# A vision block on one core: shift rows inside the feature tile, key sums turned into another bank, and a new order of the attention products

## Chip, cores and metric

The kernel runs on one core of a Trainium2 chip. The metric is the device time of one execution in microseconds (us), as the median of several runs.

## What is computed

Images are pooled to tokens; one layer of linear (feature-map) attention and one mixture-of-experts layer follow. Only the attention part bears on the change:

```python
h = tok(x, channel_weights)            # (64, 196, 192): 16x16 sum pooling, then 12 channels -> 192
q, k, v = split(layernorm(h) @ W_qkv)  # 12 heads of 16
def features(data, proj, is_query):    # proj: (44, 16)
    dash = (data / 2) @ proj.T
    diag = sum(data ** 2) / 8
    stab = max(dash, axis=-1) if is_query else max(dash)
    return (exp(dash - diag - stab) + 1e-4) / sqrt(44)
q1, k1 = features(q, proj, True), features(k, proj, False)
kv   = einsum('bhnm,bhnd->bhmd', k1, v)
z    = 1 / einsum('bhnm,bhm->bhn', q1, k1.sum(axis=2))
h    = h + (einsum('bhnm,bhmd->bhnd', q1, kv) * z[..., None]) @ W_proj + b_proj
h    = h + moe(layernorm(h))           # 8 experts, top 2
```

## The kernel before

It has four stages. (1) Pooling: the images stream in, VectorE and ScalarE pool them, and TensorE already turns the normalised 12-channel token rows into the feature tile `us` and forms the running maximum of the key products. (2) Attention, one image (196 tokens in two halves of 98) after another, 64 images. (3) The expert tiles. (4) The sum of both experts and the output. The change is in stage 2, with preparations in stage 1.

Since the tokens have only 12 channels, every product works from `us`: its 72 rows hold the 12 channels in six bf16 pieces, and its other rows up to 128 are zero. The weights `w72` hold the matching rows. Each engine runs its own list of instructions in order, written out by hand, and semaphores connect them; nothing reorders the work.

For one image b TensorE's `image` (L1475) issues:

- `front(b+1, 0)` (L1365): q and k of the next image's first half into bank `p_qk` (384 columns), its key products into `p_kd`, its query products into `p_qd`;
- `queries(b, s, 0)` (L1405): per 88 feature rows one product of `w72` with `us` and a second one, accumulated, of `ind3` with `sht`. `sht` holds the negated shift (maximum plus half square) of each token and head, in three bf16 pieces, 36 rows; `ind3` spreads a head's row over its 44 features. Six pairs per image, in three calls;
- `channel_keys` (L1416): the key sums, four f32 products of `u1s` with the weighted key features `ek` into `p_m`, and two of `u1s` with the constant column `epsc` for the 1e-4;
- `queries(b, s, 1)`, then `front(b+1, 1)`, which ends its key part with `turn_rows(b-1)` (L1396), four transposes of the last image's result;
- `key_channels` (L1430): three transposes of the key sums `kut` into `p_m`, then `queries(b, s, 2)`;
- `project(b-1)` (L1451): the output projection of the image before, four f32 products into `p_m`;
- `turn_shift(b+1)` (L1462): two small products that turn the next image's shift into `p_qd`;
- `attend(b)` (L1439): twelve f32 products of the query features with `kuw`, the key sums spread by head.

VectorE's `image` (L1195) runs in turn: sums of squares and query maximum of a half (L1140, L1145), the copy of the key sums (L1201, L1204), the other half's squares, `spread` (L1168, reads what `key_channels` wrote, gives `kuw`), the other maximum, the six small steps of `shift` (L1149, the last at L1166), `statistics` of the image before (L1186, after ScalarE's `rows`, L944), sometimes a part of the expert gate (`gate`, five parts per eight images, from image 8 on, its steps are recorded at L361 to L456), and last the reciprocal and scaling of the attention result (L1220, L1222), which wait for `attend`. ScalarE runs `tokens` (L926), the square and the exponentials of each half (L914, L916, L921), the query exponentials (L931), `turned` (L939, copies `turn_rows`' result to `ats`), `rows` (L944) and `shifted` (L950, copies the turned shift). GpSimd multiplies `ek` by its factor, once per half (`key_features`, L774), the second time only after the next image's last shift step; from image 13 on it also issues two scatters per image (three in the last three images), each of two indirect transfers (L469).

Two waits around the change: `project` waits for `kuw`, since both `key_channels` and `project` use bank `p_m`; and the first `front` of an image (L1384) waits with its query products for `shifted`, since both use `p_qd`:

```python
if not first:
    pe.wait_ge(kuw_done, 2 * b + 2)
    project(b - 1, 1 - s)
if more:
    turn_shift(b + 1)
attend(b, s)
```

## Time and profile before

| | us |
|---|---|
| median of three runs | 1689.2 |
| lowest, highest | 1687.95, 1704.36 |
| the profiled execution | 1702.46 |
| its span, first to last instruction | 1700.7 |
| TensorE busy | 1202.7 (71%) |
| VectorE busy | 1201.0 (71%) |
| ScalarE busy | 775.9 (46%) |
| GpSimd busy | 648.1 (38%) |

The trace was taken in the profiled execution; times in its rows count from the first instruction. A group of rows gives the operation with its output and inputs; "x8" means eight records in one row, and an f32 product has two records. The idle time in brackets stands with what ended it. PEld is TensorE's weight load, which runs beside its products.

### The profile page before, as it was taken

To read this page: it belongs to the slowest core of one execution; us is meant where nothing else is said; L and a number is where in the kernel's file an instruction comes from. 1 tells how busy PE (TensorE), PEld (TensorE's weight loads), DVE (VectorE), ACT (ScalarE), POOL (GpSimd) and SP (SyncE) were. 2 spreads that over 40 slices of the span, in tenths; PEclk is the share of its full clock that TensorE was granted. 3 is DMA by queue.
4 is the path that set the end of the run, shared out by engine and by line. 5 is a ranking of instruction groups with operands and counts; after the bars stand their busy time and mean duration, and the time that the engine had idled before them with its cause. 6 is when DMAs were issued, how large, how long until landed. Compare 5 with 4: busy or idle time off the path is not lost. (4 is left out here: it accounts for less than half of the span.)

```text
span 1700.7 us, 28706 instructions
## 1 busy us (share of the span) xinstructions
PE 1202.7 (71%) x8261; PEld 975.7 (57%) x8261; DVE 1201.0 (71%) x2668; ACT 775.9 (46%) x2097; POOL 648.1 (38%) x690
## 2 busy tenths in 40 slices
PE   0303234345789998989899898589999999999600
PEld 0203122133367776767677676478888888888500
DVE  5686868888656878787887888357655665555386
ACT  1423413332145554545545554257666666666400
POOL 5000000000022265666666565546566544444400
PEclk9999999999999999999999999899999999999955
DMA  9999989994000111111111111256677666666398
GB/s 381 425 427 397 397 340 350 382 416 162 1 1 12 50 53 33 35 35 35 33 35 34 32 38 31 66 166 202 202 218 239 192 186 187 178 178 180 114 335 332
DMA packets 150701, 302.36 MB, mean 178 GB/s; under 512 B 53021, under 2 KB 116835, under 8 KB 139875
## 3 DMA queue, kind: packets, MB, share of 16 engines
q1 hardware_dynamic: 100012, 244.46, 40.5%
q0 software_dynamic: 23280, 42.66, 7.5%
q10 hardware_dynamic: 27335, 14.36, 2.8%
q8 instruction: 32, 0.52, 0.1%
q14 instruction: 42, 0.34, 0.1%
HBM read 242.30 MB, written 58.88 MB: 177 GB/s over the span
## 5 line engine op out<-in xcount | busy, mean ns | idle before, releaser
L1810 POOL DMA_INDIRECT y_d<-work x224 | 217.1, 969 | 232.4 <-ACT work L1654 177.0
L1012 DVE TENSOR_REDUCE h<-h 128x14 f32<-128x3584 f32 x63 | 244.5, 3881 | 69.3 <-DMA h<-in_x_dram 69.3
L469 POOL DMA_INDIRECT slots_d<-h,work x256 | 247.5, 967 | 72.5 <-issue 64.1
L1622 PE MATMUL p_qt<-us,work 128*128 128x192 f32 x1344 | 231.8, 329 | 14.5 <-issue 14.5
L1622 PEld LDWEIGHTS p_qt<-us,work 128*128 128x128 f32 x1344 | 216.9, 190 | 28.0 <-issue 28.0
L837 ACT ACTIVATE h<-h 128x256 f32<-128x256 f32 x294 | 117.5, 400 | 239.8 <-DMA h<-in_x_dram 123.4
L774 POOL TENSOR_TENSOR work<-work 98x528 f32<-98x528 f32 x128 | 137.5, 1075 | 223.5 <-ACT work L921 173.2
L1727 DVE TENSOR_TENSOR xtr<-p_kd,xtr 128x512 fp32r<-128x512 f32 x112 | 71.7, 682 | 143.1 <-ACT xtr L1671 143.1
L1446 PE MATMUL p_qt<-kuw,work 128*98 128x104 f32 x1536 | 154.5, 258 | 0.0
L1446 PEld LDWEIGHTS p_qt<-kuw,work 128*98 128x98 f32 x1536 | 143.5, 167 | 5.0
L914 ACT ACTIVATE work<-p_qk 98x384 f32<-98x384 f32 x128 | 62.2, 486 | 125.9 <-PE p_qk L1372 125.8
L1661 ACT ACTIVATE work<-p_qk,work 128x512 f32<-128x512 f32 x56 | 38.6, 690 | 162.6 <-PE p_qk L1613 162.6
L1302 PE MATMUL p_qk<-gram,work 12*98 12x12 f32 x256 | 47.9, 317 | 89.9 <-DMA work<-pooled_d 89.9
L931 ACT ACTIVATE work<-p_qt 88x392 f32<-88x392 f32 x192 | 91.4, 490 | 37.1 <-PE p_qt L1412 37.1
L1302 PEld LDWEIGHTS p_qk<-gram,work 12*98 12x98 f32 x256 | 45.0, 279 | 101.0 <-issue 79.4
L1410 PE MATMUL p_qt<-us,w 128*88 (+1 forms) x384 | 85.1, 261 | 11.2 <-DVE work L1222 11.2
L1145 DVE TENSOR_REDUCE qm<-p_qd 98x12 f32<-98x528 f32 x128 | 89.1, 696 | 0.2 <-PE p_qd L1392 0.2
L916 ACT ACTIVATE work<-p_kd,kmx 98x528 f32<-98x528 f32 x128 | 89.0, 695 | 0.0
L595 POOL DMA_DIRECT2D work<-pooled_d x4 | 2.7, 675 | 219.8 <-DMA pooled_d<-h 176.8
L1654 ACT ACTIVATE work<-work 128x192 f32<-128x192 f32 x224 | 83.0, 444 | 5.3 <-DVE work L1756 5.3
L1140 DVE TENSOR_REDUCE ss<-work 98x24 f32<-98x384 f32 x128 | 70.4, 550 | 18.6 <-ACT work L914 18.3
L1456 PE MATMUL p_m<-wvp,ats 128*98 128x200 f32 x256 | 68.9, 351 | 17.9 <-ACT ats L939 11.2
(284 smaller groups left out, 2877.0 us busy)
## 6 DMA issues: line engine op xcount, KB each, us to landing
h<-in_x_dram SPq DMA_DIRECT2D x84, 1792.0 KB, 13.1
work<-slots_d SPq DMA_DIRECT2D x56, 400.0 KB, 3.6
work<-y_d SPq DMA_DIRECT2D x64, 294.0 KB
us<-in_L_ffn_W_dram SPq DMA_DIRECT2D x56, 288.0 KB
us<-in_L_ffn_W_dram SPq DMA_DIRECT2D x56, 192.0 KB
us<-in_L_ffn_W_dram SPq DMA_DIRECT2D x112, 96.0 KB
out_dram<-h ACTq DMA_DIRECT2D x32, 294.0 KB
work<-in_L_ffn_b_dram SPq DMA_DIRECT2D x56, 96.0 KB
```

Source lines behind the costliest of these rows:

```text
L469: pool.indirect_dma_start(out=slots_d[:, :], out_offset=bass.IndirectOffsetOnAxis(ap=hbi[:, k, n:n + 1], axis=0), in_=h2v[:, n, :], in_off ...
L774: pool.tensor_tensor(e, e, dk[:, s, t, :].unsqueeze(2).to_broadcast([HT, NH, M]), ALU.mult)\
L837: op = act.activation(part[:, j], part[:, j], ACT.Copy, accum_out=strips[:, r % RING, 3, j:j + 1])
L916: act.activation(ek[:, s, t, :].rearrange("p (g n) -> p g n", g=2), p_kd[0:HT, :, 0:HALF], ACT.Exp, bias=kmx[0:HT, 2:3]).then_inc(ek_done, 1)
L931: act.activation(eqt[0:PM, s, 2 * r:2 * r + 2, :], p_qt[0:PM, r % 2, 0:2 * TOK].rearrange("p (a t) -> p a t", a=2), ACT.Exp).then_inc(eq_d ...
L1012: dve.tensor_reduce(strips[:, r % RING, s, :], xt[:, s, :].rearrange("p (k j l) -> p j k l", k=PATCH, l=PATCH), AX.XY, ALU.add).then_inc(p ...
L1145: dve.tensor_reduce(qm[:, s, t, :].rearrange("p (g h) -> p g h", g=2), p_qd[0:HT, :, 0:HALF].rearrange("p g (h m) -> p g h m", m=M), AX.X, ...
L1302: pe.matmul(p_qk[0:HT, C * t:C * t + C], pcr[:, at + HT * t:at + HT * t + HT], gram[:, :], start=True, stop=True)
L1410: pe.matmul(p_qt[0:PM, r % 2, TOK * a:TOK * a + TOK], w72[:, CDQ + PM * p:CDQ + PM * p + PM], u, start=True, stop=False)
L1446: mm = pe.matmul(p_qt[0:HT, 1, col:col + WIN], eqt[:, s, p, HT * t:HT * t + HT], kuw[:, s, WIN * p:WIN * p + WIN], start=(p == 0), stop=(p ...
L1622: mm = pe.matmul(p_qt[:, q // 2, D * (q % 2):D * (q % 2) + D], hid[:, m, 128 * q:128 * q + 128], w2t[:, s, m, :], start=(m == 0), stop=(m ...
L1810: pool.indirect_dma_start(out=y_d[:, :], out_offset=bass.IndirectOffsetOnAxis(ap=ydst[:, s, q:q + 1], axis=0), in_=ys[:, s, q, :], in_offs ...
```

## The change

It consists of six edits.

1. The 36 shift rows go into the feature tile: `us` now has channel rows 0 to 63, the image's shift in rows 64 to 99 and the last eight channel rows in 100 to 107. `w72` gets a second set of query columns, in which rows 64 to 99 hold `ind3`. `queries` issues one product where it issued two. `sht` is gone. For this, the feature transposes of stage 1 (`channel_rows`) issue two products per half image instead of one, and the weights are placed by 15 small transfers instead of 6.
2. `ek` gets a constant 1e-4 column behind each half of its features (`EW` = 265), so that the key products give the 1e-4 sums too, and the `epsc` products go.
3. `key_channels` writes to columns 384 to 461 of `p_qk`, as three plain f32 products with 26 columns, instead of three transposes with 64 into `p_m`. It stands behind `queries(b, s, 2)` and waits for the second square of the image.
4. `project` no longer waits for `kuw`; `attend` stands ahead of `turn_shift`.
5. ScalarE copies `turned` ahead of the second key exponential.
6. GpSimd issues one scatter between the two multiplies of an image and the rest behind the second; its multiply addresses the features as two groups.

```diff
@@ tensor, queries
-                        pe.matmul(p_qt[0:PM, r % 2, TOK * a:TOK * a + TOK], w72[:, CDQ + PM * p:CDQ + PM * p + PM], u,
-                                  start=True, stop=False)
-                        mm = pe.matmul(p_qt[0:PM, r % 2, TOK * a:TOK * a + TOK], ind3[:, PM * p:PM * p + PM], sht[:, :],
-                                       start=False, stop=True)
+                        mm = pe.matmul(p_qt[0:PM, r % 2, TOK * a:TOK * a + TOK], w72[:, WC + PM * p:WC + PM * p + PM], u,
+                                       start=True, stop=True)
@@ channel_keys
-                            pe.matmul(p_m[UW * g:UW * g + UW, 0:HALF], u1s[:, s, t, g, :],
-                                      ek[:, s, t, HALF * g:HALF * g + HALF], start=(t == 0), stop=(t == 1))
-                    for t in range(2):
-                        mm = pe.matmul(p_m[0:2 * UW, HALF:HALF + 1], u1s[:, s, t, :, :].rearrange("p g c -> p (g c)"),
-                                       epsc[0:HT, 0:1], start=(t == 0), stop=(t == 1))
+                            mm = pe.matmul(p_m[UW * g:UW * g + UW, 0:EW], u1s[:, s, t, g, :],
+                                           ek[:, s, t, g, :], start=(t == 0), stop=(t == 1))
@@ key_channels
+                    rows = ident[0:2 * UW, 0:2 * UW].rearrange("p (g c) -> p g c", g=2)[:, :, 0:UC]
                     for a in range(3):
-                        mm = pe.transpose(p_m[0:PK, 2 * UW * a:2 * UW * (a + 1)], kut[:, a, :],
-                                          ident[0:2 * UW, 0:2 * UW])
+                        mm = pe.matmul(p_qk[0:PK, 2 * D + 2 * UC * a:2 * D + 2 * UC * (a + 1)], kut[:, a, :], rows,
+                                       start=True, stop=True)
@@ image
-                    key_channels(b)
                     pe.wait_ge(eq_done, 3 * b + 1)
                     queries(b, s, 2)
+                    if more:
+                        pe.wait_ge(sq_done, 2 * b + 4)
+                    key_channels(b)
                     if not first:
-                        pe.wait_ge(kuw_done, 2 * b + 2)
                         project(b - 1, 1 - s)
+                    attend(b, s)
                     if more:
                         turn_shift(b + 1)
-                    attend(b, s)
@@ tensor, channel_rows (stage 1)
-                            mm = pe.matmul(p_kd[0:K6, g % 2, HT * t:HT * t + HT],
-                                           uu[:, GG * g + t, :], identb[0:HT, 0:HT], start=True, stop=True)
+                            pe.matmul(p_kd[0:SH0, g % 2, HT * t:HT * t + HT],
+                                      uu[:, GG * g + t, 0:SH0], identb[0:HT, 0:HT], start=True, stop=True)
+                            mm = pe.matmul(p_kd[SH0:KS, g % 2, HT * t:HT * t + HT],
+                                           uu[:, GG * g + t, K6 - KS + SH0:K6], identb[0:HT, 0:HT],
+                                           start=True, stop=True)
@@ scalar, front and shifted
-                    act.activation(ek[:, s, t, :].rearrange("p (g n) -> p g n", g=2), p_kd[0:HT, :, 0:HALF],
-                                   ACT.Exp, bias=kmx[0:HT, 2:3]).then_inc(ek_done, 1)
                     if turn is not None:
                         turned(*turn)
+                    act.activation(ek[:, s, t, :, 0:HALF], p_kd[0:HT, :, 0:HALF],
+                                   ACT.Exp, bias=kmx[0:HT, 2:3]).then_inc(ek_done, 1)
...
-                    act.copy(sht[0:3 * NH, :], p_qd[0:3 * NH, 0, HALF:HALF + TOK]).then_inc(sht_done, 1)
+                    act.copy(us[SH0:SH1, bass.ds(TOK * b, TOK)], p_qd[0:3 * NH, 0, HALF:HALF + TOK]).then_inc(sht_done, 1)
@@ vector, spread
-                        src = p_m[0:PK, 0:3 * 2 * UW].rearrange("p (a g c) -> p a g c", a=3, g=2)[:, :, g, 0:UC]
+                        src = p_qk[0:PK, 2 * D:2 * D + 6 * UC].rearrange("p (a g c) -> p a g c", a=3, g=2)[:, :, g, :]
@@ gpsimd
-                    e = ek[:, s, t, :].rearrange("p (h m) -> p h m", m=M)
-                    pool.tensor_tensor(e, e, dk[:, s, t, :].unsqueeze(2).to_broadcast([HT, NH, M]), ALU.mult)\
+                    e = ek[:, s, t, :, 0:HALF].rearrange("p g (h m) -> p g h m", m=M)
+                    d = dk[:, s, t, :].rearrange("p (g h) -> p g h", g=2)
+                    pool.tensor_tensor(e, e, d.unsqueeze(3).to_broadcast([HT, 2, NH // 2, M]), ALU.mult)\
                         .then_inc(k1_done, 1)
...
-                    for n in rows_of(b):
+                    rows = rows_of(b)
+                    for n in rows[:1]:
...
                     if b < B - 1:
                         key_features(b + 1, (b + 1) % 2, 1)
+                    for n in rows[1:]:
```

On TensorE, from the last query products of one image to the start of the next image's front, there stood before (L1410 and L1412 queries, L1456 and L1458 `project`, L1466 `turn_shift`, L1446 `attend`, L1372 the next front; L1435 is `key_channels`):

```order
L1435 MATMUL p_m<-ident,work 90x64 [waits kut_done,cst]
L1435 MATMUL p_m<-ident,work 90x64 x2
L1410 MATMUL p_qt<-us,w 88x196 [waits eq_done]
L1412 MATMUL p_qt<-sht,ind 88x196
L1410 MATMUL p_qt<-us,w 88x196
L1412 MATMUL p_qt<-sht,ind 88x196
L1456 MATMUL p_m<-wvp,ats 98x200 [waits pl_in1,ats_done,kuw_done]
...
L1466 MATMUL p_qd<-negib,s 36x98 [waits sh_step]
L1466 MATMUL p_qd<-negib,s 36x98
L1446 MATMUL p_qt<-kuw,work 98x104 [waits eq_done,kuw_done]
L1446 MATMUL p_qt<-kuw,work 98x104 x11
```

The query products ran between the transposes and the wait for `kuw`, and the shift's turn ahead of `attend`.

At the same place of TensorE's list there stands now (L1427 queries, L1448 `key_channels`, L1469 and L1471 `project`, L1459 `attend`, L1479 `turn_shift`, L1389 to L1409 the next front):

```order
L1427 MATMUL p_qt<-us,w 88x196 [waits eq_done]
L1427 MATMUL p_qt<-us,w 88x196
L1448 MATMUL p_qk<-ident,work 90x26 [waits kut_done,cst,sq_done]
L1448 MATMUL p_qk<-ident,work 90x26 x2
L1469 MATMUL p_m<-wvp,ats 98x200 [waits pl_in1,ats_done]
...
L1459 MATMUL p_qt<-kuw,work 98x104 [waits eq_done,kuw_done]
L1459 MATMUL p_qt<-kuw,work 98x104 x11
L1479 MATMUL p_qd<-negib,s 36x98 [waits sh_step]
L1479 MATMUL p_qd<-negib,s 36x98
L1389 MATMUL p_qk<-w,us 98x384 [waits sq_done]
```

`project` has lost its wait for `kuw`, `attend` follows it directly, and the shift's turn now stands right ahead of the next front.

On GpSimd, in an image with two scatters, there stood before (L774 the multiply, L469 the scatters' transfers):

```order
L774 TENSOR_TENSOR work<-work 98x528 [waits dk_done]
L469 DMA slots_d<-h,work 108544x200 [waits hb_out2]
L469 DMA slots_d<-h,work 108544x200
L469 DMA slots_d<-h,work 108544x200 [waits hb_out3]
L469 DMA slots_d<-h,work 108544x200
L774 TENSOR_TENSOR work<-work 98x528 [waits sh_step,dk_done]
```

All four transfers stood between the two multiplies.

On GpSimd there stands now (L778 the multiply, L471 the transfers):

```order
L778 TENSOR_TENSOR work<-work 98x2x264 [waits dk_done]
L471 DMA slots_d<-h,work 108544x200 [waits hb_out2]
L471 DMA slots_d<-h,work 108544x200
L778 TENSOR_TENSOR work<-work 98x2x264 [waits sh_step,dk_done]
L471 DMA slots_d<-h,work 108544x200 [waits hb_out3]
L471 DMA slots_d<-h,work 108544x200
```

The second multiply has moved up past one scatter.

## Rows read from the trace of the kernel before

**Rows 1.** Windows: stretch, busy us (instructions) per engine, granted clock, DMA share, GB/s.

```profile
600.00:700.00 100.00, 90.47 (x786) 71.92 (x785) 76.19 (x231) 50.27 (x134) 64.16 (x65) 1.00 0.15 45
```

**Rows 2.** Timeline of TensorE over one image: start, us, engine, line, operation [idle before].

```profile
539.19 0.33 PE L1372 MATMUL p_qk<-w,us 128*98 128x384 bf16 x1
...
540.23 1.09 PE L1423 MATMUL p_m<-work,u1s 98*32 98x264 f32 x8
...
541.25 0.39 PE L1426 MATMUL p_m<-epsc,u1s 98*64 98x1 f32 x4
...
541.58 0.28 PE L1410 MATMUL p_qt<-us,w 128*88 x1
...
541.95 0.32 PE L1372 MATMUL p_qk<-w,us 128*98 128x384 bf16 x1
...
542.33 0.50 PE L1401 MATMUL p_kd<-ident,work 98*72 98x98 f32 x4
...
542.99 0.37 PE L1435 MATMUL p_m<-ident,work 64*90 64x64 f32 x3
...
543.29 0.28 PE L1410 MATMUL p_qt<-us,w 128*88 x1
...
544.22 0.58 PE L1456 MATMUL p_m<-wvp,ats 128*98 128x200 f32 x2 [0.39 <-ACT ats L939]
...
545.30 0.50 PE L1458 MATMUL p_m<-wvp,ats 128*98 128x200 f32 x2
...
545.91 0.11 PEld L1466 LDWEIGHTS p_qd<-negib,s 98*36 98x36 bf16 x2 [0.44 <-DVE s L1166]
...
546.10 2.38 PE L1446 MATMUL p_qt<-kuw,work 128*98 128x104 f32 x24
...
548.32 0.33 PE L1372 MATMUL p_qk<-w,us 128*98 128x384 bf16 x1
```

**Rows 3.** Timeline of ScalarE and VectorE in the same image.

```profile
539.63 0.49 ACT L914 ACTIVATE work<-p_qk 98x384 f32<-98x384 f32 x1 [1.90 <-PE p_qk L1372]
...
542.21 0.42 DVE L1204 TENSOR_REDUCE work<-work 64x6 f32<-64x264 f32 x1
...
546.33 0.31 ACT L950 CAST sht<-p_qd 36x196 bf16<-36x196 f32 x1
...
546.74 0.23 ACT L926 COPY u1s<-ut 98x48 f32 x1
```

**Rows 4.** Timeline of VectorE and GpSimd around one image with gate work.

```profile
720.15 0.30 DVE L1220 RECIPROCAL rd<-p_qt 98x24 f32<-98x24 f32 x1
...
725.63 0.18 DVE L1166 CAST s<-shf 98x24 bf16<-98x24 f32 x1
...
726.32 0.62 DVE L1186 BATCH_NORM_STATS2 bn<-h 98x6 f32<-98x192 f32 x2 [0.51 <-ACT h L944]
...
726.80 0.95 POOL L469 DMA_INDIRECT slots_d<-h,work  x1 [0.30 <-issue]
...
727.37 1.54 DVE L407 COPY h<-work 98x32 f32<-98x32 f32 x1
...
727.77 1.08 POOL L774 TENSOR_TENSOR work<-work 98x528 f32<-98x528 f32 x1
...
730.45 0.30 DVE L1220 RECIPROCAL rd<-p_qt 98x24 f32<-98x24 f32 x1
```

**Rows 5.** Timeline of VectorE: the same instruction eight images apart.

```profile
750.76 0.31 DVE L1220 RECIPROCAL rd<-p_qt 98x24 f32<-98x24 f32 x1
...
828.15 0.31 DVE L1220 RECIPROCAL rd<-p_qt 98x24 f32<-98x24 f32 x1
```

**Rows 6.** Groups by line in the window 520 to 1080, GpSimd's transfers.

```profile
L469 POOL DMA_INDIRECT slots_d<-h,work x204 | 197.3, 967 | 56.8 <-issue 50.8 <-DVE s L1166 5.2 <-POOL h L552 0.8
```

**Rows 7.** Timeline of GpSimd: a copy with a strided operand.

```profile
443.18 0.35 POOL L746 COPY work<-work 98x192 bf16<-98x192 bf16 x1
```

**Rows 8.** Timeline of TensorE: two groups of the feature transposes.

```profile
448.00 0.87 PE L1318 MATMUL p_kd<-identb,work 98*72 98x98 bf16 x8 [0.80 <-DVE h L1107]
```

More of the change, by code:

```diff
@@ L38 @@
 HALF = HM // 2
+EW = HALF + 1
 PAIRS = NH // 2
@@ L48 @@
 K6 = 6 * C
+SH0 = 64
+SH1 = SH0 + 3 * NH
+KS = K6 + 3 * NH
 NPART = 6 * HD
@@ L174, in vit_block @@
         cwg, end = carve(end, C + 1, [GC], of=h2)
+        ind3, end = carve(end, 128, [HM], BF16, of=h2)
         assert end <= NT * GC
         kmx = sb("kmx", [128, 3])
-        ek, end = carve(0, HT, [2, 2, HM])
+        ek, end = carve(0, HT, [2, 2, 2, EW])
         ut = sb("ut", [HT, NT, C])
@@ L815, in _ @@
                         key_features(b + 1, (b + 1) % 2, 1)
+                    for n in rows[1:]:
+                        if n % GT == 0:
+                            pool.wait_ge(gate_d, GSTEPS * (n // GT + 1))
+                        scatter(pool, n)
             @block.scalar
@@ L885, in _ @@
                 for r, part in enumerate((0, 1, 2, 0, 1, 0)):
-                    act.dma_start(w72[C * r:C * r + C, :], wparts[:, part, :]).then_inc(w72_in, 16)
+                    for at, c0, c1 in ((C * r, 0, min(C, SH0 - C * r)), (SH1, SH0 - C * r, C)):
+                        if c0 < c1:
+                            act.dma_start(w72[at:at + c1 - c0, 0:WC], wparts[c0:c1, part, :]).then_inc(w72_in, 16)
+                            act.dma_start(w72[at:at + c1 - c0, WC:WC + HM], wparts[c0:c1, part, CDQ:CDQ + HM])\
+                               .then_inc(w72_in, 16)
+                act.dma_start(w72[SH0:SH1, WC:WC + HM], ind3[0:3 * NH, :]).then_inc(w72_in, 16)
                 def channel_rows(p):
```

34 lines of the change are left out of this document (16 added, 18 removed).

## The prediction

> **What bounds the kernel now.** I read three views. First the windows: in a stretch of 100 us of attention TensorE is busy for 90, at the full granted clock, with the weight loads beside it, VectorE for 76, ScalarE for 50 [rows 1]. So TensorE sets the pace there, and the question is what its list of one image consists of. Second the timeline of one image without gate work: from one front (539.19) to the next (548.32) is 9.13 us, and the starts of the blocks inside divide it completely [rows 2]. Third the timeline of an image with gate work: from one reciprocal (720.15) to the next (730.45) is 10.30 us, and there VectorE runs without a pause except the 0.51 us in which it waits for ScalarE [rows 4]. Eight images with five gate parts take 828.15 - 750.76 = 77.4 us [rows 5]; three of them at 9.13 leave 10.0 for each gated one. So TensorE bounds the 29 images without gate work, and VectorE those with it, 30 of 35 (the first five run before the scatters begin), and each kind needs a sum of its own.
>
> **An image bound by TensorE.** Blocks before, from the starts in [rows 2]: front, first queries 1.04; key products 1.02; 1e-4 products 0.33; second queries 0.37; second front 1.04; transposes 0.30; last queries and the wait behind them 0.93; `project` and the wait behind it 1.69; turned shift 0.19; `attend` 2.22. Together 9.13.
>
> - Shift rows in the tile: four query products take 0.37 with 0.03 to 0.04 of entry, about 0.085 each. Two of four go in three places: 3 x 0.17 = 0.51 off. The front's own products already use 128 rows and cost the same. One more column in the key products is nothing.
> - The 1e-4 products: 0.33 off [rows 2].
> - The wait ahead of `project`: last queries need 0.37 of the 0.93, so 0.56 off, if its other condition, `ats`, is early enough. Before, it was ats that ended this wait (0.39 idle) [rows 2]; now the copy stands ahead of the key exponential, about 0.4 earlier, and `key_channels` fills the gap, so nothing is left of it.
> - The wait ahead of the shift's turn: three products of `project` start 1.08 apart in all, a fourth makes 1.42; the rest of 1.69 is 0.27, spent until VectorE's last shift step (0.44 idle on the weight side) [rows 2]. With `attend` moved ahead, that step is 2.2 us early: 0.27 off.
> - `key_channels` as plain products: three transposes took 0.30, 0.10 per record. Now there are six records. The 1e-4 products, with a single column, still took 0.33 / 4 = 0.08 per record [rows 2], so the load is the floor, not the columns. Bounds: 6 x 0.08 = 0.49, and 6 x 0.17 = 1.0 (a record of `project` with 200 columns). I take 0.10 as the nearest in weight columns, 0.60: 0.30 added.
> - The turned shift is now last. The copy of it started 0.42 behind the turn (545.91 to 546.33) and took 0.31 [rows 2, 3]; TensorE spends 0.19 on the turn and 0.39 on the first three products of the front before the ones that wait. 0.73 - 0.58 = 0.15 added. Bounds: 0, since ScalarE was finishing `rows` then and is free now, to 0.5, if the copy into `us` is late. Behind the wait stand the front, the queries and all of the image.
>
> Sum: 9.13 - 0.51 - 0.33 - 0.56 - 0.27 + 0.30 + 0.15 = 7.91, 1.22 less.
>
> What is late next? ScalarE does the shift copy and `tokens` before the first square, 0.3 us later than before against the front. It was idle 1.90 us there [rows 3], so its own load is no limit; the chain square, sums, maximum, key-sum copy then ends about 3.2 us into the image (it ended at 542.21 + 0.42, 3.44 into the image, before [rows 3]), and `key_channels` is due at 3.35. The new wait for the second square is met at about 3.2. These are ties; I take them as hidden, and up to 0.3 us each if not. Queued behind them are `project` and `attend`. GpSimd: 1.275 per transfer (0.967 with 0.3 of gap, [rows 6]), four of them 5.1, two multiplies 2.15, with gaps 7.4: under 7.91, but not by much.
>
> The Trainium skill (page TensorE: Matmul & The Clock Gate, section LDWEIGHTS) gives a weight load as its columns divided by 1.2 in ns, an estimate of 75 ns for 90 columns, against the 0.08 to 0.10 us per record of [rows 2]. By it `key_channels` would take 0.45 and the kernel would end some 9 us earlier. No row has just these products; I keep the row's value, and the difference lies inside the forecast's own range.
>
> **An image bound by VectorE.** Its chain from [rows 4]: reciprocal to last shift step 5.66, wait 0.51, statistics to gate 0.53, gate part 3.60. In the gate part the copy at L407 takes 1.54, where a cast of 24 values takes 0.18 and this one has 32; it ends 0.06 behind the GpSimd multiply (727.77 + 1.08), and it stood still during the end of the transfer before it too. So 1.36 of 3.60 is blocked time. After: the wait goes (`project` no longer waits for `kuw`). The multiply starts at the last shift step, since one scatter no longer stands ahead of it, and runs 1.08, of which statistics (one operand) cover about half: 0.6 stays blocked, 0.76 is off. `key_channels` is later and longer by about 0.15. Sum: 10.30 - 0.51 - 0.76 + 0.15 = 9.2. The other parts have smaller waits and blocks; I take 0.95 off 10.0 on average, so 9.05. Bounds: 0 (block and wait return elsewhere) to 1.4.
>
> The Trainium skill (page SBUF — State Buffer, section SBUF: two separate sides) has the port pair of VectorE and GpSimd as a lock held for the whole of one instruction. The row shows more than one multiply's length, 1.36 against 1.08, the rest during the transfer ahead of it. By the rule alone 0.48 would be off in place of 0.76, some 9 us less gain over the kernel.
>
> **Sum.** Cycle of eight: 5 x 9.05 + 3 x 7.91 = 69.0 against 77.4, 8.4 less; six such cycles (images 16 to 63) 50. The first 16 images, GpSimd without scatters in most, 15 x 1.1 = 16.5. The last three images have six transfers each, 6 x 1.275 + 2.15 = 9.8 on GpSimd: 3 given back. Stage 1: eight feature transposes take 0.87 [rows 8], 0.11 each; the last two parts of 16 half images each stand in nobody's shadow and get 16 more each, 3.5; in the earlier parts I take them as covered by the stream of images. Weight transfers and memsets: beside the stream, 0 to 1. Experts and output are untouched. Total -50 - 16.5 + 3 + 3.5 = -60. The profiled execution would be 1702.5 - 60 = 1642; it lies 13 above the median of its runs, and from 1689.2 I get **1629 us**.
>
> **Rivals.**
>
> - The gated images don't shorten: the freed time of VectorE is blocked again, now by the second scatter and the multiply behind it. For it: this block is larger than I can explain. Against: transfers with no multiply next left the shift steps undisturbed. Costs 30 x 0.95 = 28: 1657.
> - The late shift copy sets the pace: front waits 0.5 longer than my 0.15, in each image. For: it is the one new link from the end of an image to the start of the next. Against: ScalarE is idle there. 63 x 0.5 = 31: 1660.
> - All small terms fall well (products at 0.08, no stall, gate images 1.4 less): 1612.
> - Slower: GpSimd's multiply in its new form, two groups of six by 44 behind a gap, is costly. Place: L778, in all images with scatters. GpSimd's image is 5.1 + 0.1 + 2m; with m = 1.07 it is hidden, from m = 2.25 it exceeds the present mean of 9.7 and decides. At three times, m = 3.2, it is 11.6: 51 x 1.9 = 97 more, less the 10 of the first images, about 1775. Against: a copy of 192 values with gaps took 0.35 us, 1.8 ns a value, no more than the multiply's 2.0 without [rows 7, 4].
> - Only instructions go, not time: VectorE's chain turns out to be the pace in every image, 1689. Against: 1.2 us waits for `attend` at its end.
>
> **Chances.** Forecast 0.74 (own range 1615 to 1645), gated images 0.08, late shift 0.07, all well 0.05, nothing 0.03, slower 0.03. A measurement of this kernel can tell about 1% from no change. Faster by over 1%: 0.93, within 1%: 0.04, slower: 0.03. Range for 8 in 10: 1610 to 1657; it takes in the half of both unfavourable rivals and the 15 us by which single runs differ.
>
> **What would show it.** Front to front 7.9 without gate work, about 9.1 with; six records of `key_channels` in 0.5 to 0.6; no idle ahead of `project` and the shift's turn; 0.1 to 0.2 ahead of the first front's query products; multiply at 1.07; 32 more transposes, 3.5 us, before the first exponential. Wrong if front to front stays over 8.5, or if VectorE's gate parts still show single steps over 1 us.

## The result, and the profile after

The changed kernel takes **1628.93 us** (median of 4 runs, 1626.43 to 1630.32) against 1689.99 for the kernel before (4 runs, 1687.95 to 1704.36): a ratio of 0.962, 95% interval 0.9565 to 0.9674. Forecast were 1629.0 and a range of 1610 to 1657. The profiled execution takes 1629.69 with a span of 1627.9.

The page of the changed kernel, busy time of each engine:

```profile
PE 1163.7 (71%) x7941; PEld 949.3 (58%) x7941; DVE 1178.1 (72%) x2668; ACT 776.4 (48%) x2097; POOL 650.1 (40%) x690
```

Windows of the changed kernel, the stretch of [rows 1]:

```profile
600.00:700.00 100.00, 94.38 (x794) 75.47 (x793) 85.84 (x282) 55.90 (x150) 69.62 (x70) 1.00 0.13 38
```

All four engines are busier in these 100 us than in [rows 1] (TensorE 94.38 for 90.47, VectorE 85.84 for 76.19): more images pass in the same time. VectorE was 14 us behind TensorE and is now 9 behind.

TensorE over one image without gate work, with the two rows of its neighbours on which something hangs:

```profile
657.24 0.36 PE L1389 MATMUL p_qk<-w,us 128*98 128x384 bf16 x1
...
657.45 0.31 ACT L964 CAST us<-p_qd 36x196 f32 x1 [1.84 <-PE p_qd L1479]
...
657.87 0.17 PEld L1409 LDWEIGHTS p_qd<-w,us 128*98 x2 [0.30 <-issue]
...
658.40 1.09 PE L1438 MATMUL p_m<-work,u1s 98*32 98x265 f32 x8
...
659.42 0.36 PE L1427 MATMUL p_qt<-us,w 128*88 x2
...
659.63 0.33 PE L1389 MATMUL p_qk<-w,us 128*98 128x384 bf16 x1
...
660.58 0.33 PE L1427 MATMUL p_qt<-us,w 128*88 x2
...
660.84 0.66 PE L1448 MATMUL p_qk<-ident,work 64*90 64x26 f32 x6
...
661.43 0.58 PE L1469 MATMUL p_m<-wvp,ats 128*98 128x200 f32 x2
...
661.61 0.38 DVE L1190 TENSOR_TENSOR kuw<-p_qk,umask 90x78 f32<-90x78 f32 x2 [0.32 <-PE p_qk L1448]
...
662.86 2.30 PE L1459 MATMUL p_qt<-kuw,work 128*98 128x104 f32 x24
...
665.09 0.26 PE L1479 MATMUL p_qd<-negib,s 98*36 98x98 bf16 x2
...
665.29 0.36 PE L1389 MATMUL p_qk<-w,us 128*98 128x384 bf16 x1
```

Front to front is 665.29 - 657.24 = 8.05 here, and in the first images the reciprocals are 7.95 apart (9.13 in [rows 2]). The bracket ahead of `project` (0.39 there) and the one ahead of the shift's turn (0.44 there) are gone. What is left to wait for is the 0.30 ahead of the weight load at L1409, where the front waits for the shift copy L964. (The weight side also stands idle ahead of the second queries, beside the key products; these take the same 1.02 as before.)

VectorE and GpSimd around an image with gate work, the one that answers to [rows 4]:

```profile
683.00 0.30 DVE L1234 RECIPROCAL rd<-p_qt 98x24 f32<-98x24 f32 x1
...
688.76 0.18 DVE L1180 CAST s<-shf 98x24 bf16<-98x24 f32 x1
688.85 0.61 DVE L1200 BATCH_NORM_STATS2 bn<-h 98x6 f32<-98x192 f32 x2
...
689.09 1.06 POOL L778 TENSOR_TENSOR work<-work 98x528 f32<-98x528 f32 x1 [1.00 <-DVE s L1180]
...
689.38 0.92 DVE L363 TENSOR_TENSOR work<-h,work 98x128 f32<-98x128 f32 x1
...
690.54 0.17 DVE L409 COPY h<-work 98x32 f32<-98x32 f32 x1
...
692.26 0.30 DVE L1234 RECIPROCAL rd<-p_qt 98x24 f32<-98x24 f32 x1
```

Reciprocal to reciprocal is 9.26 (10.30 before). The wait of 0.51 ahead of the statistics is gone, the copy that took 1.54 takes 0.17, and the multiply lies against the instruction at L363 in its place.

The same instruction eight images apart, as in [rows 5]:

```profile
641.99 0.31 DVE L1234 RECIPROCAL rd<-p_qt 98x24 f32<-98x24 f32 x1
...
710.89 0.31 DVE L1234 RECIPROCAL rd<-p_qt 98x24 f32<-98x24 f32 x1
```

68.90 us against 77.4. The eight distances are 8.80, 9.27, 9.57, 9.04, 7.20, 7.97, 8.04 and 9.01. Those of 7.20, 7.97 and 8.04 end images without gate work, and the first of them, right behind the gate work, is the shortest; before, the same three took 8.33, 9.19 and 9.19.

VectorE's waits in attention (changed kernel, 520 to 1010; us in total, times, longest), then the same view of the kernel before (520 to 1085):

```profile
DVE kuw L1190 <- PE p_qk L1448: 20.2, 57, 0.9
DVE ss L1154 <- ACT work L928: 13.3, 36, 0.7
DVE rd L1234 <- PE p_qt L1459: 12.7, 19, 0.7
```

```profile
DVE rd L1220 <- PE p_qt L1446: 34.3, 23, 1.9
DVE bn L1186 <- ACT h L944: 26.9, 57, 0.9
```

The wait for `attend` has gone from 34.3 to 12.7, the one for the projected rows (L1186) has left the list but for one instance, and in their place stands a short wait for the turned key sums.

The end of attention is the one place that got worse. GpSimd there, after and before:

```profile
1016.47 0.96 POOL L471 DMA_INDIRECT slots_d<-h,work  x1 [0.30 <-issue]
1024.94 0.52 POOL L1811 MEMSET xtr<- 64x512 f32 x1 [7.51 <-POOLq L605]
```

```profile
1088.04 0.96 POOL L469 DMA_INDIRECT slots_d<-h,work  x1 [0.31 <-issue]
1096.51 0.52 POOL L1797 MEMSET xtr<- 64x512 f32 x1 [7.51 <-POOLq L603]
```

In both, the expert block starts 7.51 us behind the end of GpSimd's last transfer. VectorE's last reciprocal was at 1088.80 before, beside the last transfer, and is at 1011.57 now, with one transfer running and four more to come. From it to the memset is 7.7 before and 13.4 after.

Stretch by stretch, from the two profiled executions (start of the first front, reciprocals of images 0, 15 and 63, first memset of the experts):

| stretch | before | after | difference |
|---|---|---|---|
| first front to reciprocal 0 | 22.7 | 20.1 | -2.6 |
| reciprocal 0 to 15 | 138.3 | 124.8 | -13.5 |
| 15 to 63 | 466.1 | 415.5 | -50.7 |
| 63 to the experts' memset | 7.7 | 13.4 | +5.7 |
| attention in all | 634.9 | 573.7 | -61.1 |
| from there to the end of the span | 604.2 | 603.0 | -1.2 |

The first row is not all a gain of the change: the same stretch takes 20.1 in the profiled execution of the changed kernel and 17.3 in that of e12 below, which is the same kernel.

The stage before attention ended at 461.64 in the profiled execution of before and at 451.20 in that of after. That is no gain of the change: an execution of e7 below, whose code of that stage is that of the kernel before, ended it at 448.66. The profiled execution of before is one of those that take some 13 us longer, all of it in that first stage.

### The profile page after: what moved, and what is told of

The parts are those of the page before. It is cut to its first block and busy times, and to the rows that moved or that the text cites. A ratio compares the mean times of both kernels' runs of the same rounds, so it can differ in the third digit from the quotient of the medians.

```text
span 1627.9 us, 28157 instructions
## 1 busy us (share of the span) xinstructions
PE 1163.7 (71%) x7941; PEld 949.3 (58%) x7941; DVE 1178.1 (72%) x2668; ACT 776.4 (48%) x2097; POOL 650.1 (40%) x690
## 3 DMA queue, kind: packets, MB, share of 16 engines
q1 hardware_dynamic: 100012, 244.46, 42.1%
## 5 line engine op out<-in xcount | busy, mean ns | idle before, releaser
L471 POOL DMA_INDIRECT slots_d<-h,work x256 | 249.9, 976 | 68.5 <-issue 65.3
L778 POOL TENSOR_TENSOR work<-work 98x528 f32<-98x528 f32 x128 | 136.5, 1067 | 165.1 <-DVE s L1180 95.2
L1459 PE MATMUL p_qt<-kuw,work 128*98 128x104 f32 x1536 | 149.2, 254 | 0.5 <-DVE kuw L1190 0.5
L1459 PEld LDWEIGHTS p_qt<-kuw,work 128*98 128x98 f32 x1536 | 148.3, 167 | 1.1 <-DVE kuw L1190 0.6
L745 POOL COPY work<-work 98x384 bf16<-98x384 bf16 (+1 forms) x5 | 3.7, 736 | 208.7 <-DVE work L1107 208.7
L1733 DVE TENSOR_SCALAR work<-work 128x192 f32<-128x192 f32 x224 | 71.3, 382 | 15.5 <-DMA work<-slots_d 15.5
L1347 PE MATMUL p_qd<-w,us 128*112 128x264 bf16 x112 | 38.2, 444 | 61.2 <-DVE h L1121 61.2
L964 ACT CAST us<-p_qd 36x196 f32 (+1 forms) x64 | 20.0, 313 | 121.7 <-PE p_qd L1479 121.7
```

The source lines that it names most:

```text
L471: pool.indirect_dma_start(out=slots_d[:, :], out_offset=bass.IndirectOffsetOnAxis(ap=hbi[:, k, n:n + 1], axis=0), in_=h2v[:, n, :], in_off ...
L778: pool.tensor_tensor(e, e, d.unsqueeze(3).to_broadcast([HT, 2, NH // 2, M]), ALU.mult)\
L1459: mm = pe.matmul(p_qt[0:HT, 1, col:col + WIN], eqt[:, s, p, HT * t:HT * t + HT], kuw[:, s, WIN * p:WIN * p + WIN], start=(p == 0), stop=(p ...
```

## The experiments

e1 to e6 are the changed kernel with one edit each, e7 is the kernel before with one, e8 is a larger edit of the changed kernel, e9 to e11 build on e8 and e6, and e12 is the changed kernel run again. Times are medians, and the differences are against the 1628.93 of the changed kernel where nothing else is said; "attention" is first front to the experts' memset, 573.7 in the changed kernel.

**e1: GpSimd's old order.** Edit 6 is undone, but the multiply's new form stays.

```diff
-                    rows = rows_of(b)
-                    for n in rows[:1]:
+                    for n in rows_of(b):
...
-                    for n in rows[1:]:
-                        if n % GT == 0:
-                            pool.wait_ge(gate_d, GSTEPS * (n // GT + 1))
-                        scatter(pool, n)
```

> The changed kernel with only GpSimd's old order: both scatters of an image again stand ahead of its second multiply. My account: the multiply falls into VectorE's gate part again, and the 0.76 us per gated image that I credited to it come back: a cycle of eight goes from 68.9 to about 72.7, six cycles 23 us; in images without gate work the second multiply now ends about 9.4 us into an image of 7.95, 0.4 behind the next key products, so they lengthen too. About 1655 us. Rival: the order on GpSimd gives nothing, the shorter gated images come from the wait for kuw that is gone; then 1629 within 3, and the cycle stays 68.9.

Measured: 1665.49 (1662.59 to 1667.13), ratio to before 0.9817 (0.9767 to 0.9867); 36.6 more than the changed kernel. VectorE and GpSimd in one gated image of e1:

```profile
681.06 0.96 POOL L471 DMA_INDIRECT slots_d<-h,work  x1 [0.31 <-issue]
681.51 1.66 DVE L390 TENSOR_SCALAR work<-work 98x16 f32<-98x16 f32 x1
682.05 1.07 POOL L778 TENSOR_TENSOR work<-work 98x528 f32<-98x528 f32 x1
```

An instruction over 16 values, 0.17 where GpSimd leaves it alone, takes 1.66: it ends with the multiply behind the transfer. The gated images are at 9.7 to 10.8, the ungated 0 to 0.5 longer, a cycle of eight at 74.8 (72.7 expected). GpSimd's order is worth all of the gated images' gain and more, so the rival that it doesn't count falls. Attention takes 611.0, 37.3 more: 3.1 by image 15, 42.1 in the six cycles behind it (about 6 in each, and 12.4 in the last, where one image takes 15.58 with six transfers ahead of the multiply), and 7.8 less behind the last reciprocal, since no transfer is left there.

**e2: two products for one.** Each query product is followed by one with zero weights on the same columns, as many instructions as before the change (the zero tile and its memset aside).

```diff
-                        mm = pe.matmul(p_qt[0:PM, r % 2, TOK * a:TOK * a + TOK], w72[:, WC + PM * p:WC + PM * p + PM], u,
-                                       start=True, stop=True)
+                        pe.matmul(p_qt[0:PM, r % 2, TOK * a:TOK * a + TOK], w72[:, WC + PM * p:WC + PM * p + PM], u,
+                                  start=True, stop=False)
+                        mm = pe.matmul(p_qt[0:PM, r % 2, TOK * a:TOK * a + TOK], zerob[:, 0:PM], u,
+                                       start=False, stop=True)
```

> The changed kernel with a second product of the same size behind each query product (zero weights, added to the sum, so the values stay). It gives TensorE back the six products per image that the change removed. My account: 0.51 us in each of the 29 images that TensorE bounds, hidden in those that VectorE bounds: +15, 1644 us; the cycle of eight rises by 1.5. Rival: TensorE's length counts in every image, +0.51 x 64 = +33, 1661 us, the cycle rises by 4.1. Second rival: nothing, since VectorE sets the pace everywhere: 1629.

Measured: 1642.32 (1640.86 to 1643.51), 13.4 more. Reciprocal to reciprocal in the first images 8.46 instead of 7.95, 0.51 as the term said. In the later cycles three of five gated images keep their length and the first two lengthen by 0.45; a cycle of eight is at 70.7 to 70.8, 1.9 more for an expected 1.5 and a rival's 4.1. The account held.

**e3: the 1e-4 products of their own.** Edit 2 is undone.

```diff
-                            mm = pe.matmul(p_m[UW * g:UW * g + UW, 0:EW], u1s[:, s, t, g, :],
-                                           ek[:, s, t, g, :], start=(t == 0), stop=(t == 1))
+                            pe.matmul(p_m[UW * g:UW * g + UW, 0:HALF], u1s[:, s, t, g, :],
+                                      ek[:, s, t, g, 0:HALF], start=(t == 0), stop=(t == 1))
+                    for t in range(2):
+                        mm = pe.matmul(p_m[0:2 * UW, HALF:HALF + 1], u1s[:, s, t, :, :].rearrange("p g c -> p (g c)"),
+                                       ek[:, 0, 0, 0, HALF:EW], start=(t == 0), stop=(t == 1))
```

> The changed kernel with the two f32 products of one column for the 1e-4 sums back behind the key products. My account: 0.33 us in the images that TensorE bounds, +10, 1639 us, and 1.0 more in a cycle of eight. Rival: the key sums are due at the same time as VectorE's chain there (a tie), and the copy of them starts 0.33 later, which then counts in gated images too: +21, 1650 us.

Measured: 1638.24 (1636.41 to 1639.03), 9.3 more; ungated images 8.27, 0.32 longer, a cycle of eight 69.9, 1.0 more as expected. The rival's 21 did not come.

**e4: the shift's turn ahead of attend.** Half of edit 4 is undone.

```diff
-                    attend(b, s)
                     if more:
                         turn_shift(b + 1)
+                    attend(b, s)
```

> The changed kernel with the turned shift ahead of attend again. My account: attend now waits for VectorE's last shift step. In an image without gate work project ends 1.0 us ahead of that step, so attend starts 1.0 later, and the 0.15 to 0.2 wait of the front for the shift copy goes: +0.8 x 29 = +23, gated images hide it, 1652 us. Rival: as in the kernel before, where this wait was only 0.27: +0.1 x 29 = +3, 1632 us.

Measured: 1655.14 (1653.75 to 1658.24), 26.2 more. TensorE, ScalarE and VectorE in one image of e4 (the wait is 0.97 or 0.98 in four images):

```profile
651.96 0.33 PE L1389 MATMUL p_qk<-w,us 128*98 128x384 bf16 x1
...
657.13 0.50 PE L1471 MATMUL p_m<-wvp,ats 128*98 128x200 f32 x2
...
658.38 0.18 DVE L1180 CAST s<-shf 98x24 bf16<-98x24 f32 x1
...
658.61 0.26 PE L1479 MATMUL p_qd<-negib,s 98*36 98x98 bf16 x2 [0.98 <-DVE s L1180]
...
658.91 0.31 ACT L964 CAST us<-p_qd 36x196 bf16<-36x196 f32 x1 [0.75 <-PE p_qd L1479]
...
661.02 0.33 PE L1389 MATMUL p_qk<-w,us 128*98 128x384 bf16 x1
```

Ungated images are at 8.89, and the total is the account's (1652) and not the rival's (1632). The turn comes 658.61 - 651.96 = 6.65 into the image, and before the change it came 545.91 - 539.19 = 6.72 into it [rows 2]: VectorE's chain sets that moment, and it hasn't moved. What has moved is TensorE, whose last product of `project` now starts 1.48 ahead of the turn. Successive products of `project` start 0.34 apart, so 1.14 of the 1.48 is lost there, where it was 0.27 before. Against that stands what this order saves: the copy L964 is done long before the front, and the front with its first queries takes 0.88 instead of 1.16. Net 0.86 per ungated image; by the distances of the reciprocals it is 0.84 to 0.94, and 1.4 in the image right behind the gate work.

**e5: the key exponential first.** Edit 5 is undone.

```diff
-                    if turn is not None:
-                        turned(*turn)
                     act.activation(ek[:, s, t, :, 0:HALF], p_kd[0:HT, :, 0:HALF],
                                    ACT.Exp, bias=kmx[0:HT, 2:3]).then_inc(ek_done, 1)
+                    if turn is not None:
+                        turned(*turn)
```

> The changed kernel, but ScalarE makes the copy of the turned key sums behind the key exponential again, as before the change. Theory (the prediction's term of 0.56 us ahead of project): the copy comes about 0.4 us later, key_channels fills 0.59 us of the time until project, so project waits some 0 to 0.2 us in an image: cycle of eight 69 to 70 us, the whole 0 to 10 us later, I say 1633. Rival (the place of the copy decides the wait ahead of project, whatever stands between): TensorE is idle 0.4 us ahead of project in each of 63 images, 25 us, 1654. A second rival (the key exponential in front lets VectorE's spread and sums start earlier, so the old place is better): under 1627.

Measured: 1636.26 (1635.98 to 1637.15), 7.3 more; ungated images 8.24 to 8.44, attention 582.6. TensorE in e5 ahead of `project`:

```profile
656.01 0.66 PE L1448 MATMUL p_qk<-ident,work 64*90 64x26 f32 x6
...
656.96 0.58 PE L1469 MATMUL p_m<-wvp,ats 128*98 128x200 f32 x2 [0.30 <-ACT ats L953]
```

`project` starts 0.95 behind the start of `key_channels`, not 0.59. So beside the other edits the gap between the last queries and `project` would be 0.95, where it was 0.56 before: `key_channels` fills 0.59 of it, and the copy's new place takes away the other 0.36. The theory gave 0 to 0.2 for that second part and the rival 0.4 with 25 us in all. In most ungated images the rival was nearer, but four of the five gated images of a cycle keep their length, a cycle of eight is at 69.9 (69 to 70 expected), and so the sum was the theory's.

**e6: fewer transfers in the last images.** `LATE` (how many images at the end send three pairs) is 1 instead of 3.

```diff
-LATE = 3
+LATE = 1
```

> The changed kernel, but only the last image sends three transfers to GpSimd more than the usual two, where the last three did: the transfers are then two earlier in their work and GpSimd's queue ends attention earlier. Theory: the end of the attention block is GpSimd's last transfer plus 7.5 us (1017.4 to 1024.94 in the changed kernel, 1089.0 to 1096.51 before), and it lags the last statistics of VectorE by about 1.4 us; with fewer transfers behind the last statistics the block ends up to 4 us earlier, the whole 1625 to 1628. Rival: the block's end is set by another engine's last work (PE, ACT, DVE all end near 1016.6), the transfers are beside it: 1629, no change, or some us more because the transfers of earlier images come to stand in front of them.

Measured: 1640.47 (1637.5 to 1641.76), 11.5 more, which neither expected. Attention takes 566.5 us for 573.7, but 2.9 of the difference lie ahead of the first reciprocal, where the same code varies as much; 0.8 lie in the images and 3.6 behind the last reciprocal, which is what the edit gains. And the experts lost 18 us: TensorE in e6 stands still once, behind VectorE, which waits for the load of x.

```profile
1287.66 1.25 DVE L1733 TENSOR_SCALAR work<-work 128x192 f32<-128x192 f32 x4 [16.02 <-DMA work<-slots_d]
...
1289.04 1.11 PE L1606 MATMUL p_kd<-ident,work 128*128 128x128 f32 x4 [15.24 <-DVE work L1733]
```

GpSimd sends what attention left over, one pair of transfers with each tile of the experts, and the loads of the second half of the tiles wait for all of them. Two pairs more are two tiles more; e11 tries this.

**e7: the kernel before, with the new order on GpSimd alone.**

```diff
-                    for n in rows_of(b):
+                    rows = rows_of(b)
+                    for n in rows[:1]:
...
+                    for n in rows[1:]:
+                        if n % GT == 0:
+                            pool.wait_ge(gate_d, GSTEPS * (n // GT + 1))
+                        scatter(pool, n)
```

> The kernel before, with nothing changed but the order on GpSimd: one transfer of the image, then the multiply of the spread products, then the other. Theory (the prediction's term for images with gate work): the gated images lose the blocked part of L407 and its like, 0.5 to 1.0 us each in 30 of them, the ungated stay at 9.13: cycle of eight 77.4 down to 73 to 75, the whole 1689 - 15 to 30, I say 1667. Rival (in the kernel before, VectorE's end is waited for late: the shift's turn stands ahead of attend, so GpSimd's order counts only together with that change): at least 1683.

Measured: 1669.86 (1667.26 to 1682.12) against 1697.85 for before beside it (6 runs, 1690.48 to 1706.89), ratio 0.9847 (0.9766 to 0.9927). A cycle of eight is 73.6. The gated images are at 8.9 to 9.75, 9.34 on average for 10.14 before; the ungated are where they were or up to 0.3 longer (8.6 behind the gate work, else 9.13). Attention is 612.1 for 634.9, 22.8 less. The theory held. This one edit alone brings more than a third of what the whole change brings.

**e8: gate work in seven pieces.** The same gate instructions, spread over seven images of eight instead of five; transfers start two images later, and the last five images send three pairs.

```diff
-LATE = 3
+LATE = 5
...
-        PARTS = 5
+        LAST_AT = [GB * (q + 1) + 6 for q in range(NG - 2)] + [GB * (NG - 1) + 4]
+
+        def parts_at(b):
+
+            q, k = b // GB - 1, b % GB
+            if q < NG - 2:
+                return (q, (k,)) if k < 7 else None
+            return (q, ((0,), (1,), (2, 3), (4, 5), (6,))[k]) if k < 5 else None
+        PARTS = 7
```

> The changed kernel with the same gate work of VectorE cut into seven pieces in seven images of eight, where it was five in five; transfers start two images later and the last five images send three more. Theory: an image is bound by TensorE (7.95) or by VectorE (9.13 on average with gate work); VectorE's gate work of 5 x (9.13 - 7.95) = 5.9 us beyond cover fits in part into the 2 x 0.8 us that it had idle in the ungated images: cycle of eight 68.9 down to about 66 to 67.5, six cycles 9 to 17 less, last images 3 to 6 more for the transfers: 1620. Rival 1 (blocked time decides: each piece of gate work meets GpSimd's multiply once, seven meetings in place of five cost 2 x 0.6 us): cycle 69 to 70, 1632. Rival 2 (GpSimd's later start makes its tail the end of attention): cycle shorter, but the last images at 10 us and over, 1630 to 1640.

Measured: 1636.39 (1632.5 to 1637.86), and not the 1620 of the theory, though its cycle held: a cycle of eight is 67.0 (66.8 to 67.4) instead of 68.9. Attention takes 561.1 us instead of 573.7, 10.0 of the 12.6 behind the first reciprocal. Against it stands a stop of 15.05 us in the experts, as in e6, with the same number of pairs left over (it sends 103 in attention, as e6 does; the changed kernel 105).

**e11: e6 with the leftovers sent earlier.** In the first two tiles of the experts GpSimd sends two pairs.

```diff
-                whole = NT - GT - SENT
+                MORE = 2
+                whole = NT - GT - SENT - MORE
...
-                    if n < whole:
-                        scatter(pool, SENT + n)
+                    if n < MORE:
+                        scatter(pool, SENT + 2 * n)
+                        scatter(pool, SENT + 2 * n + 1)
+                    elif n < whole:
+                        scatter(pool, SENT + n + MORE)
...
```

> The changed kernel with one image instead of three that sends three pairs of transfers, as in e6, and in the expert block GpSimd sends two pairs of transfers instead of one in each of the first two tiles, so that its last pair goes out at the same tile as in the changed kernel. Theory (what e6 gained in attention was lost because its last pair went out two tiles later, and the loads of x for the second half of the tiles wait for it: TensorE stood still 15.24 us at 1289): no such gap, attention ends 3 us earlier than in the changed kernel from its last reciprocal on, 1629 - 3 + 1 for the late first tiles: 1627. Rival (the gap has another cause, a fixed one in the expert block): 1640 as e6.

**e12: the changed kernel on the same chip.**

> The changed kernel itself, unedited, beside the others on the same chip. Every theory: 1629, with up to 5 us more if this chip is like that of the second group; it is the measure for e9 to e11.

Measured: e12 1626.61 (1626.25 to 1629.31), e11 1623.49 (1620.92 to 1628.79). The stop is gone. TensorE in 1200 to 1300, in e6 and then in e11:

```profile
1200.00:1300.00 100.00, 82.92 (x443) 73.84 (x442) 49.66 (x133) 52.94 (x104) 55.66 (x59) 0.91 0.60 182
```

```profile
1200.00:1300.00 100.00, 97.25 (x546) 86.93 (x545) 60.89 (x162) 65.81 (x127) 62.60 (x66) 1.00 0.73 215
```

So the stop came from the pairs left over, and the rival of a fixed gap falls. Against e12 the gain is 3.1 by the medians, with ranges that overlap, so it is not shown by the times; behind the first reciprocal attention takes 549.5 in e11 and 553.9 in e12.

**e9: e8 with the leftovers sent earlier**, the same edit in the expert block.

> e8 (gate work in seven pieces) with two pairs of transfers instead of one in each of the first two tiles of the expert block. Theory: e8's attention was 10 to 12 us shorter (recip 0 to 63: 530.6 against 540.3) and its gap of 15.05 us in the expert block goes: 1636.4 - 15 + 1 = 1622. Compared with the changed kernel run on the same chip: 9 to 12 us less, ratio 0.993. Rival (gap not from the pairs): 1636.

Measured: **1618.74** (1618.24 to 1619.71), ratio to before 0.9522 (0.9473 to 0.9572), 7.9 less than e12 on the same chip and without overlap: it beats both kernels. The theory had 9 to 12 less.

**e10: e9 with `LATE = 3` and four tiles that send two pairs.**

> e9 with three images instead of five that send three pairs of transfers in attention, and four tiles of the expert block that send two. Theory: the last images lose the two that GpSimd stretched (10.0 and 9.9 us where their kind takes 8.7 and 8.3), 3 us, and the end of attention 2.5 us; the expert block's four first tiles have 8 transfers of 1.27 us each, 10.2 against a tile's 8.7, 1.5 us late each, which two tile buffers may hide in part: 1617 to 1623, I say 1619. Rival (late tiles cost their full 6 us): 1623 to 1626.

Measured: 1618.83 (1615.17 to 1622.72), the same as e9. The two images that were to lose 3 us keep their 9.99 and 9.89. In the profiles the images up to the last reciprocal take 5.3 less than in e9, 4.8 of it in the very last (see the last section); 4.2 come back between that reciprocal and the memset.

## Why the prediction was right, point by point

- **Total.** -60 forecast, -61.1 measured by the medians, and the parts behind it are mostly right as well: a cycle of eight 69.0 forecast, 68.9 measured. The 0.1 is closer than its terms: the gated images are 0.09 longer than forecast (9.14), and the three ungated of a cycle are 7.74 on average, 0.17 shorter. The split of the 77.4 before had the same slip: [rows 5] was divided with 9.13 for each ungated image, but the three in it take 8.9 on average and the gated 10.14, not 10.0. As differences both kinds came out well: 1.00 per gated image (0.95 forecast), 1.16 per ungated (1.22).
- **Ungated image: 7.91 forecast, 7.95 to 8.05 measured, 7.20 right behind the gate work.** By its blocks, in the image shown at 657.24: front with first queries 1.16 (1.02 forecast), keys 1.02 (1.02), second queries 0.21 (0.20), second front 0.95 (1.04), last queries 0.26 (0.20), `key_channels` 0.59 (0.60), `project` 1.43 (1.42), `attend` 2.23 (2.22), turn 0.20 (0.19). The misses are the first (+0.14), the fourth (-0.09) and the fifth (+0.06). In the first the wait for the shift copy costs 0.28 to 0.30, not 0.15. The copy ends at 657.45 + 0.31 = 657.76, 0.71 behind the turn's start, which is the 0.73 of the forecast; the 0.11 from there to the weight load that waits for it (657.87) was left out. It is the "late shift copy" rival at a fraction of its size.
- **Shift rows in the tile, 0.51; 1e-4 products, 0.33.** e2 gives 0.51 and e3 0.32 per ungated image: both shown.
- **Wait ahead of `project`, 0.56.** Gone. e5 shows that beside the other edits the copy's new place is worth 0.36. The move of `key_channels` and the dropped wait for `kuw` were not undone by themselves. The rows bound the second: `kuw` is written until 661.61 + 0.38 = 661.99, and `project` starts at 661.43, so by an estimate from these rows the old wait would cost up to 0.56 in this place.
- **Wait ahead of the shift's turn, 0.27.** Right as a difference of the two kernels, wrong as the value of the edit: beside the other edits the wait would be 1.14 and the edit is worth 0.86 (e4), because what the others take from TensorE's list turns into waiting for VectorE.
- **`key_channels`, 0.30 added: right.** Six records take 0.59, 0.10 each, and the value from the rows (0.60) held. The Trainium skill (page TensorE: Matmul & The Clock Gate, section LDWEIGHTS) gives a weight load as its columns divided by 1.2 in ns, an estimate of 75 ns for each of these records and 0.45 for the six; the trace does not bear that out as the price of a record.
- **Gated image: 9.2 forecast for the one of [rows 4], 9.26 measured; mean 9.05 against 9.14.** Blocked time fell from 1.36 (1.54 - 0.18) to 0.64 (0.92 for the L363 instruction, 0.28 where it runs free), 0.72 for a forecast of 0.76, and the longest single instruction of the gate work now takes 0.95. That it is GpSimd's order is shown from both sides, by e1 and e7.
- **First 16 images: -16.5; -16.1 measured** (2.6 + 13.5), in part by luck. The 2.6 lies in a stretch that differs by 2.9 between two profiles of the changed kernel. The 13.5 is short of 15 x 1.1: the seven distances without gate work gave 1.17 each, the eight behind them, five of them gated, 0.66 each.
- **Last images: +3; a term was missing.** The six cycles with the last images gave 50.7 for a forecast of 50 - 3 = 47, but behind the last reciprocal 5.7 came back for which the sum had nothing. It did not see that the block ends with GpSimd, at the last transfer plus 7.5 us. Before, the last transfer ended at 1089.00 and the last statistics 4.6 later; now it is 1.1 behind them (1017.43 and 1016.38), since the other engines became faster and GpSimd has as many transfers as before. e6 and e11, with fewer transfers at the end, bring the 13.4 behind the last reciprocal down to 9.8.
- **Stage 1: +3.5; the step was wrong.** It assumed that 16 more transposes in each of the last two parts cost 0.11 each. In the part shown here they cost nothing. TensorE in the changed kernel, the first of the last part:

```profile
437.55 0.29 PE L1332 MATMUL p_kd<-identb,work 98*64 98x98 bf16 x1 [0.80 <-DVE h L1121]
...
437.64 0.28 PE L1332 MATMUL p_kd<-identb,work 98*64 98x98 bf16 x1
437.71 0.28 PE L1334 MATMUL p_kd<-identb,work 98*44 98x98 bf16 x1
437.72 0.28 PE L1332 MATMUL p_kd<-identb,work 98*64 98x98 bf16 x1
```

  The products come in pairs of one with 64 and one with 44 rows, a pair every 0.08, and the part takes 437.55 to 440.17, 2.62, where it took 448.00 [rows 8] to 450.61, 2.61. The whole stage still ends 1.4 to 4.3 later than in e7's single profile (450.06 to 452.91 in twelve profiles of the new form, 448.66 there), but from the transposes of the third part on both take the same, 362.85 to 451.20 and 360.36 to 448.66; the difference arises ahead of them, and its cause was not tried.
- **Cover.** For attention alone the sum had -63.5, and -61.1 came: 5.7 more at its end, against 3.7 less in the six cycles. The +3.5 of stage 1 then made the total fit, and what that stage really costs stays open. A total that fits within 1 us is in part luck.
- **Rivals.** Gated images that don't shorten, and no gain at all: ruled out by the distances above. Slow multiply: ruled out, it takes 1.06 in its new form. All well (1612): not reached; e9 gets near it (1618.7) by another way.

## What to carry to other kernels

Sum an image once per bounding engine, from the starts of the blocks in the timeline: two such sums, weighted by how many images are of each kind, gave the gain of a cycle, 8.4 forecast and 8.5 measured. Check the split against more than one image of each kind: the ungated images were not all alike here. A wait that an edit removes is no constant: its size depends on what the other edits take from the engine in front, so undoing five pieces of the change one by one costs 93 us here (36.6, 13.4, 9.3, 26.2, 7.3) where all of it brings 61. When a stage gets faster, ask what ends it and what it hands over: work that an off-path engine leaves to the next stage can stop it much later (15 us in e6 and e8), and sending it earlier turned a version that looked no better into the fastest.

## What the runs showed of the hardware that was not expected

- **The instruction of VectorE that stands still is the one just ahead of GpSimd's multiply, not every one beside its transfers.** In the kernel before, GpSimd issues a transfer from 726.80 to 727.75 and starts the multiply at 727.77 [rows 4]. Beside the transfer these two run first:

```profile
726.85 0.28 DVE L361 TENSOR_TENSOR work<-h,work 98x128 f32<-98x128 f32 x1
727.16 0.28 DVE L406 TENSOR_REDUCE work<-work 98x16 f32<-98x128 f32 x1
```

  They keep their 0.28, while the copy behind them (727.37, 1.54) stands still from 0.40 ahead of the multiply until its end. The shift steps, beside transfers with no multiply next, stay at 0.18. In another image of the kernel before it is a two-operand instruction over 16 values, 0.18 where it runs free:

```profile
793.84 0.96 POOL L469 DMA_INDIRECT slots_d<-h,work  x1 [0.31 <-issue]
794.26 1.68 DVE L361 TENSOR_TENSOR work<-work 98x16 f32<-98x16 f32 x1
794.83 1.08 POOL L774 TENSOR_TENSOR work<-work 98x528 f32<-98x528 f32 x1
```

  In e1 it is a tensor_scalar (1.66, from 0.54 ahead of the multiply). In each of the three, the instruction ends with the multiply. So copy, tensor_scalar and two-operand instruction alike can pay for the end of a transfer and the multiply behind it; one that starts beside the multiply alone pays for the rest of the multiply only (0.92 at L363). Whether a reduction would stand still too, and what GpSimd does in the 0.4 to 0.6 us ahead of the multiply, was not tried.
- **Products with 64 and 44 output rows, in different rows of one bank, ran beside each other** at no cost: 16 half images took 2.62 us as pairs and 2.61 before, as single products with 72 rows.
- **From GpSimd's last transfer to its first instruction in the next block pass 6.9 to 7.5 us** in every run of which the place was read (7.51 in the kernels before and after and in e5, 7.18 in e6, e8, e9 and e11, 6.86 in e10), while the last reciprocal of VectorE is anywhere from 5.6 (e1) to 13.4 us ahead of it.
- **A short stop is dear where the clock follows.** In e9's profile the last image's key products wait 1.4 us for GpSimd's multiply, and the granted clock falls from 1.00 to 0.51 behind it, the lower of TensorE's two levels: the eight products take 1.99 where they took 1.09. Windows of e9:

```profile
980.00:994.00 14.00, 13.53 (x117) 11.32 (x115) 11.32 (x33) 8.13 (x23) 11.54 (x13) 1.00 0.17 49
994.00:996.00 2.00, 0.36 (x2) 0.16 (x2) 0.77 (x3) 0.78 (x2) 1.97 (x2) 1.00 0.26 79
996.00:1001.00 5.00, 4.89 (x24) 3.27 (x25) 1.20 (x4) 1.37 (x3) 3.88 (x5) 0.51 0.16 47
```

  In e8's profile the same wait left the clock at 1.00, so the last image took 8.64 there and 13.11 in e9. GpSimd's transfers ended the block in both, and from the first reciprocal to the memset e9 takes only 1.2 more. Why the clock fell in one and not in the other stays open.
